# Staging of the first |W2| blocks, the order of norm and |L1| sums in group 1, and the last layernorm in a two-layer recurrent kernel

### Which function is being tuned?

```python
xn = layernorm(x)
s  = L0_attn(xn, ...)                  # shift-mix, norm, k and v, scan over time, output map
h  = gelu(xn @ tern(W1).T + b1)        # tern(w) = clip(round(w / mean|w|), -1, 1)
g  = silu(h @ tern(W2).T + b2)
x  = x + s * g
xn = layernorm(x)
xq = round(xn * 127 / max|xn|) / (127 / max|xn|)      # for each token
dt = clip(softplus(xq @ q(W_dt).T + b_dt), .001, 1)   # q: ternary, scaled by mean|w|
b, c = clip(xq @ q(W_x).T + b_x, -5, 5) in halves
alpha = exp(clip(dt * A, -10, 0)); prefix = cumprod(alpha)
y  = prefix * cumsum(dt * b / shift(prefix)) * tanh(c)
g  = silu(xn @ (tern(weight).T * mean|weight|))
x  = x + y * g
```

### What does the change do?

Three edits. The first nine |W2| blocks go through buffers 0 to 2 only. In group 1's FFN, VectorE and ScalarE take the norm's steps of block p ahead of the |L1| sums of block p. The last layernorm (group 3) is replaced: all four tiles of 128 tokens are transposed into the eight PSUM banks, VectorE takes the mean, variance, largest and least value of each from there, the quantisation scales of all four tiles are worked out together, ScalarE makes scaled and normed copies from PSUM, and these go back through TensorE into the same banks, evacuated by ScalarE (normed) and VectorE (quantised). VectorE's epilogue of the last two columns comes ahead of the L1 tail of group 2 there.

```diff
@@ -96,6 +96,13 @@
         x1n = (at("x1n0", YT, [128, D], F32), at("x1n1", YT + 4 * 2048, [128, D], F32))
         xn1t = at("xn1tok", YT + 2 * 2048, [128, D], BF16)
         qt = at("qtok", YT + 3 * 2048, [128, D], BF16)
+
+        LG = G - 1
+        xsl = [at("xsl%d" % k, Y + 4096 * k, [128, D], F32) for k in range(2)]
+        xnl = [at("xnl%d" % k, ZU + 4096 * k, [128, D], BF16) for k in range(2)]
+        ql = [at("ql%d" % k, ZU + 4096 * (2 + k), [128, D], BF16) for k in range(2)]
+        dgl = at("diagl", ZU + 4096 * 4, [128, GW], F32)
+        lst = at("lnsmall", ZU + 4096 * 5, [128, 64], F32)
         xr = [at("xring%d" % k, YX + 2048 * k, [128, GW], F32) for k in range(3)]
         sg = [at("sgate%d" % k, YX + 3 * 2048 + 2048 * k, [128, GW], F32) for k in range(2)]
         rrow = at("rhorow", YX + 5 * 2048, [128, GW], F32)
@@ -177,6 +184,9 @@
         s_t1, s_n1, s_n2, s_amx = sem("ln2_tr"), sem("ln2_norm"), sem("ln2_norm_bf"), sem("ln2_amax")
         s_q1, s_q2, s_dg, s_rho = sem("q_round"), sem("q_bf"), sem("rho_diag"), sem("rho_mm")
         s_t2, s_t3, s_e2, s_e3, s_rrow = sem("xn1_tr"), sem("q_tr"), sem("xn1_evac"), sem("q_evac"), sem("rho_row")
+        s_tl, s_stl, s_rsl, s_scl, s_dgl = sem("last_tr"), sem("last_stat"), sem("last_rstd"), sem("last_scalars"), sem("last_diag")
+        s_xsl, s_xnl, s_ql, s_tf, s_tq = sem("last_scaled"), sem("last_norm"), sem("last_q"), sem("last_norm_tr"), sem("last_q_tr")
+        s_bf, s_bq, s_rhl = sem("last_norm_back"), sem("last_q_back"), sem("last_rho")
         s_l1 = sem("l1_mm")
         s_z, s_bt, s_ct, s_E, s_dA = sem("z_out"), sem("b_out"), sem("c_out"), sem("e_held"), sem("dta")
         s_ez, s_ln, s_alp, s_tanh, s_gate = sem("exp_z"), sem("dt_made"), sem("alpha"), sem("tanh_c"), sem("gate")
@@ -190,7 +200,7 @@
         KEEP, KEEP1 = 6, 10
         SLOT = {}
         for i in range(J):
-            SLOT["a2", i] = (0, 1, 2, 5, 6, 7)[i % 6]
+            SLOT["a2", i] = i % 3 if i < 9 else (0, 1, 2, 5, 6, 7)[i % 6]
         for T in range(KEEP, J):
             SLOT["t2", T] = (3, 4, 2, 0, 1)[(T - KEEP) % 5]
         for i in range(32 - KEEP1):
@@ -512,9 +522,39 @@
                     ffn2(g, c)
                 omm(g, 6, 6)
                 omm(g, 7, 7)
-            for p in range(J):
-                ln2_at(G - 1, p)
-            e.wait_ge(s_e3, 4 * G)
+
+            e.wait_ge(s_gate, LG * DC)
+            e.wait_ge(s_silu, G * DC)
+            e.wait_ge(s_t, G * DC)
+            e.wait_ge(s_cast, G * DC)
+            for tt in range(TT):
+                for c in range(DC):
+                    m = e.matmul(ps[:, 1024 * tt + 128 * c:1024 * tt + 128 * (c + 1)], X[LG][:, c, tt * 128:(tt + 1) * 128], identb[:],
+                                 start=True, stop=True)
+                m.then_inc(s_tl, 1)
+
+            def last_back(tt, q):
+                e.wait_ge(s_xsl, tt + 1)
+                if q:
+                    e.wait_ge(s_bf, tt + 1)
+                    e.wait_ge(s_ql, tt + 1)
+                else:
+                    e.wait_ge(s_xnl, tt + 1)
+                src = (ql if q else xnl)[tt % 2]
+                for c in range(DC):
+                    m = e.matmul(ps[:, 1024 * tt + 128 * c:1024 * tt + 128 * (c + 1)], src[:, c * 128:(c + 1) * 128], identb[:],
+                                 start=True, stop=True)
+                m.then_inc(s_tq if q else s_tf, 1)
+
+            last_back(0, False)
+            for tt in range(1, TT):
+                last_back(tt, False)
+                last_back(tt - 1, True)
+                if tt == 2:
+                    e.wait_ge(s_bq, 1)
+                    e.matmul(bank(0), onesf[:], dgl[:], start=True, stop=True)._wait_ge(s_dgl, 1).then_inc(s_rhl, 1)
+            last_back(TT - 1, True)
+            e.wait_ge(s_bq, TT)
             e.wait_ge(s_rrow, G)
             for c in range(DC):
                 l1(G - 1, c)
@@ -802,20 +842,76 @@
                 e.reciprocal(scl[:, 18:21], scl[:, 10:13])._wait_ge(s_c, m).then_inc(s_scd, 1)
 
             rec_n = 0
+            def last_norm():
+                for tt in range(TT):
+                    e.bn_stats(bst[:, 12 * tt:12 * tt + 6], bank(2 * tt))._wait_ge(s_tl, tt + 1)
+                    n = dv(e.bn_stats(bst[:, 12 * tt + 6:12 * tt + 12], bank(2 * tt + 1)))
+                    e.tensor_reduce(amx[:, tt:tt + 1], pair(2 * tt), AxX, Alu.max)
+                    e.wait_ge(s_c, n)
+                    m = e.bn_aggr(mv[:, 2 * tt:2 * tt + 2], bst[:, 12 * tt:12 * tt + 12])
+                    m.then_inc(s_stl, 1)
+                    n = dv(e.tensor_reduce(amx[:, 4 + tt:5 + tt], pair(2 * tt), AxX, Alu.min))
+                mean, big, least = mv.rearrange("p (k two) -> p k two", two=2)[:, :, 0], amx[:, 0:4], amx[:, 4:8]
+                am, rec, sr, sb, nm = [amx[:, 8:12], amx[:, 12:16], lst[:, 0:4], lst[:, 4:8], rs4[:, 4:8]]
+
+                e.wait_ge(s_stl, TT)
+                e.wait_ge(s_c, n)
+                n = dv(e.tensor_sub(big, big, mean))
+                n2 = dv(e.tensor_sub(least, mean, least))
+                e.wait_ge(s_c, n2)
+                n = dv(e.tensor_max(am, big, least))
+                e.wait_ge(s_rsl, 2)
+                n3 = dv(e.scalar_tensor_tensor(nm, mean, -1.0, rs4[:, 0:4], Alu.mult, Alu.mult))
+                e.wait_ge(s_c, n)
+                n = dv(e.tensor_mul(am, am, rs4[:, 0:4]))
+                e.wait_ge(s_c, n)
+                n = dv(e.tensor_scalar(am, am, 1e-5, None, Alu.max))
+                e.wait_ge(s_c, n)
+                n = dv(e.reciprocal(rec, am))
+                e.wait_ge(s_c, n)
+                n = dv(e.tensor_scalar(rec, rec, 127.0, None, Alu.mult))
+                e.wait_ge(s_c, n)
+                e.tensor_mul(sr, rec, rs4[:, 0:4])
+                e.tensor_mul(sb, rec, nm).then_inc(s_scl, 1)
+                n = dv(e.tensor_scalar(am, am, 1.0 / 127.0, None, Alu.mult))
+                e.wait_ge(s_c, n)
+                for tt in range(TT):
+                    m = e.tensor_scalar(dgl[:, 128 * tt:128 * (tt + 1)], identf[:], am[:, tt:tt + 1], None, Alu.mult)
+                m.then_inc(s_dgl, 1)
+
+            def last_quant(tt):
+                if tt >= 2:
+                    e.wait_ge(s_tq, tt - 1)
+                e.tensor_scalar(ql[tt % 2][:], xsl[tt % 2][:], M23, M23, Alu.add, Alu.subtract)._wait_ge(s_xsl, tt + 1).then_inc(s_ql, 1)
+
+            def last_q_back(tt):
+                e.tensor_copy(X[QS[LG]][:, :, tt * 128:(tt + 1) * 128], pair(2 * tt).rearrange("p (c t) -> p c t", t=128))._wait_ge(
+                    s_tq, tt + 1).then_inc(s_bq, 1)
+
             for g in range(1, G + 1):
-                for p in range(J):
+                if g == G:
+                    ep(LG, 6, 6)
+                    ep(LG, 7, 7)
+                    l1_tail(LG - 1, DC - 1, rec_n)
+                    last_norm()
+                    last_quant(0)
+                    for tt in range(1, TT):
+                        last_quant(tt)
+                        last_q_back(tt - 1)
+                    last_q_back(TT - 1)
+                for p in range(J if g < G else 0):
                     if g > 1:
                         if p == 0:
                             l1_tail(g - 2, DC - 1, rec_n)
-                        if g <= G and p == 1:
+                        if p == 1:
                             ep(g - 1, 6, 6)
-                        if g <= G and p == 2:
+                        if p == 2:
                             ep(g - 1, 7, 7)
+                    ln2_at(g - 1, p)
                     if g == 1:
                         for i in abs_at(p):
                             if not act_abs(i):
                                 absw(l1_col(l1_block(i)), ("a1", i), s_absd)
-                    ln2_at(g - 1, p)
                     if g == 1 and p == SCALE_P:
                         l1_scale()
                     if g == 1 and p > SCALE_P:
@@ -1017,25 +1113,55 @@
                     cast(0, c - 2)
             cast(0, 6)
             cast(0, 7)
+            def last_scaled(tt):
+                if tt >= 2:
+                    e.wait_ge(s_ql, tt - 1)
+                e.activation(xsl[tt % 2][:], pair(2 * tt), Act.Identity, scale=lst[:, tt:tt + 1], bias=lst[:, 4 + tt:5 + tt])._wait_ge(
+                    s_scl, 1).then_inc(s_xsl, 1)
+
+            def last_normed(tt):
+                if tt >= 2:
+                    e.wait_ge(s_tf, tt - 1)
+                e.activation(xnl[tt % 2][:], pair(2 * tt), Act.Identity, scale=rs4[:, tt:tt + 1], bias=rs4[:, 4 + tt:5 + tt]).then_inc(s_xnl, 1)
+
+            def last_norm_back(tt):
+                e.activation(X[LG][:, :, tt * 128:(tt + 1) * 128], pair(2 * tt).rearrange("p (c t) -> p c t", t=128), Act.Copy)._wait_ge(
+                    s_tf, tt + 1).then_inc(s_bf, 1)
+
             for g in range(1, G + 1):
-                for p in range(J):
+                if g == G:
+                    for c in (5, 6, 7):
```

(22 more changed lines are left out.)

### What does the profiler show before the change?

How to read it: one execution, slowest core, us unless ns; L and a number is a source line. 1 busy time by engine, 2 the same in 40 slices (tenths; PEclk the granted TensorE clock), 3 DMA queues, 4 the chain that set the end, 5 groups by cost and what they waited for, 6 DMA issues and landing times.

```text
span 1019.4 us, 11936 instructions; the slowest of 8 cores (1008.0 to 1019.4 us)
## 1 busy us (share of the span) xinstructions
PE 815.6 (80%) x3974; PEld 383.1 (38%) x3974; DVE 677.9 (66%) x1142; ACT 651.1 (64%) x829; POOL 94.6 (9%) x118
## 2 busy tenths in 40 slices
PE   1476569899796899887999999989999996467760
PEld 1352224444243444333454444435444442333220
DVE  5747659833785288979431688873248989539994
ACT  5678768956686767666495545648745455546651
POOL 0024400010200000111100001120000111000000
PEclk9999879999898999999899999989999998569895
DMA  8994149689977136663400112340002223001111
GB/s 236 350 343 141 62 126 329 217 273 306 288 247 207 43 72 151 127 167 73 114 1 1 11 26 58 62 94 1 2 1 31 49 45 68 26 1 19 23 21 21
DMA packets 41739, 112.93 MB, mean 111 GB/s; under 512 B 4240, under 2 KB 19344, under 8 KB 40400
## 3 DMA queue, kind: packets, MB, share of 16 engines
q1 hardware_dynamic: 31664, 84.91, 26.9%
q0 software_dynamic: 10016, 27.27, 13.6%
HBM read 94.34 MB, written 17.83 MB: 110 GB/s over the span
## 4 chain that ended last, share of the span: by engine, by line
PE 43%; issue 21%; ACT 17%; DMA 7%; DVE 6%; SPq 2%; POOL 1%; DVEq 0%; ACTq 0%; POOLq 0%
PE ps L384 14%; PE ps L420 12%; PE ps L394 10%; PE ps L482 3%; DMA stage<-w2p 3%; DMA w1f<-w1p 2%; ACT stage L920 2%; ACT hq L926 2%; ACT absdump L855 1%; SPq L272 1%; DMA w1f<-l1p 1%; ACT x1n L986 1%; DMA stage<-l1p 1%; ACT xslot L994 1%; ACT w1f L920 1%
## 5 line engine op out<-in xcount | busy, mean ns | idle before, releaser
L420 PE MATMUL ps<-xslot,l1q 128*128 128x512 bf16 x1024 | 235.9, 389 | 40.4 <-ACT l_gt L1055 21.2
L384 PE MATMUL ps<-xslot,w1q 128*128 128x512 bf16 x1024 | 246.0, 396 | 16.1 <-DVE w1q L656 8.6
L394 PE MATMUL ps<-hq,w2q 128*128 128x512 bf16 x768 | 170.5, 380 | 0.0
L420 PEld LDWEIGHTS ps<-xslot,l1q 128*128 128x128 fp8e4 x1024 | 99.6, 100 | 170.4 <-issue 61.8
L384 PEld LDWEIGHTS ps<-xslot,w1q 128*128 128x128 fp8e4 x1024 | 100.6, 101 | 138.9 <-issue 45.6
L926 ACT ACTIVATE hq<-ps,vp 128x512 bf16<-128x512 f32 x128 | 87.7, 693 | 68.1 <-PE ps L384 67.8
L394 PEld LDWEIGHTS ps<-hq,w2q 128*128 128x128 fp8e4 x768 | 75.4, 98 | 91.6 <-issue 1.6
L1048 ACT ACTIVATE l_al<-l_al 128x512 f32<-128x512 f32 x32 | 20.2, 630 | 123.2 <-DVE l_al L705 123.2
L1089 POOL DMA_DIRECT2D outT<-l_c x32 | 28.2, 881 | 586.8 <-DVE l_c L739 586.8
L920 ACT ACTIVATE stage<-stage,scl 128x1024 int32<-128x1024 f32 x51 | 57.3, 1142 | 21.6 <-DMA stage<-w2p 18.5
L694 DVE SCALAR_TENSOR_TENSOR l_z<-ps,scl,rhorow 128x512 f32<-128x512 f32 x32 | 23.8, 743 | 58.5 <-PE ps L420 58.5
(11 more groups left out here) (174 smaller groups left out, 1262.0 us busy)
## 6 DMA issues: line engine op xcount, KB each, us to landing
stage<-w2p SPq DMA_DIRECT2D x58, 512.0 KB, 6.6
w1f<-w1p SPq DMA_DIRECT2D x8, 2048.0 KB, 39.5
w1f<-l1p SPq DMA_DIRECT2D x29, 512.0 KB, 10.5
stage<-l1p SPq DMA_DIRECT2D x25, 512.0 KB, 6.0
outT<-l_c POOLq DMA_DIRECT2D x33, 256.0 KB, 5.0
xtile<-x SPq DMA_DIRECT2D x16, 512.0 KB, 15.4
xring<-xT POOLq DMA_DIRECT2D x27, 256.0 KB, 4.2
outT<-xring POOLq DMA_DIRECT2D x27, 256.0 KB, 3.6
```

The costliest lines, as they stand in the source:

```text
L384: m = e.matmul(bank(b), w1q[p][:, c * 128:(c + 1) * 128], X[g][:, c, :], start=(c == 0), stop=(c == DC - 1))
L394: m = e.matmul(bank(b), w2q[j][:, c * 128:(c + 1) * 128], hq[j][:], start=(j == 0), stop=(j == J - 1))
L420: m = e.matmul(bank(w), l1q[4 * c + w][:, d * 128:(d + 1) * 128], src[:, d, :], start=(d == 0), stop=(d == DC - 1))
```

### How fast was the old version?

| what | us |
|---|---|
| median of 3 runs | 1023.09 (1020.71 to 1023.82) |
| the profiled execution | 1020.95 |
| its span on the slowest core | 1019.4 (all cores 1008.0 to 1019.4) |
| TensorE matmuls busy | 815.6 (80%) |
| VectorE busy | 677.9 (66%) |
| ScalarE busy | 651.1 (64%) |
| GpSimd busy | 94.6 (9%) |

### What happened to the run time?

The kernel now needs 1.2% less time.

The kernel with the change takes 1010.13 us in the median of 4 runs, 0.9876 of before (95% interval 0.9857 to 0.9895). All ratios of this document compare only executions in which no die was slowed by a lower granted clock, while the medians are of all executions. The profiled execution took 1009.71 us; its slowest core is core 0 with a span of 1008.2 us. The page of before showed core 2, so lines of after are taken from core 2 where they are set against lines of before.

The account below looks back on a forecast made before the run. The prediction held the kernel bound by chains where the change acts, not by engine throughput. Its terms, 6.5, 3.5 and 6.5 us, summed to 16.5 off 1023.1, giving about 1007 us, range 1001 to 1014.

Parts of the forecast that it names:

- Last norm: Group 3's layernorm: statistics and reductions 15 us, scalars 2, ScalarE's passes 14, last transposes and copy 2.5; 6.5 us gained.
- the statistics were to begin about 1.2 us earlier than before: Last layernorm: VectorE's statistics and reductions run from about 867 to 882 us; before, statistics began just before 868.84.
- The strongest case for the other side: Last norm: PSUM reductions take twice 1.22 us, costing 10 us; ring and group 1 loads return the rest: 1024 us; slower 0.03.
- Norm's steps ahead of the |L1| sums: Group 1's FFN: TensorE's 4.06 us wait for a rounded tile goes, some returns as later load waits; 3.5 us gained.
- Three buffers for the first nine |W2| blocks: Group 0's FFN, W1 clips: 9.4 us idle from held loads; each buffer turn holds a load and sum, so 6.5 us gained.
- The sum: Whole kernel: the three parts total 16.5 us, all on the path, taking 1023.1 to about 1007 us.

### Why was the prediction right in direction and range, and where its sum was off?

The forecast was 1007 us, faster, between 1001 and 1014; measured were 1010.1 us, 0.9876 of before. Main cause of the gain: waiting taken off the path in three stages. In the means of eight cores the last norm (from the last output matmul of layer 0 to group 3's first L1 matmul) fell from 46.9 to 40.6 us, group 1's FFN (from group 0's last epilogue add to the first L1 matmul) from 79.2 to 75.3, and the W1 stage (from W1's scale to W2's) from 74.3 to 71.8.

- **Last norm, forecast 6.5 us, measured 6.3.** The sum went by durations of single instructions in the old norm (statistics 0.68 us, reduction 1.22, ScalarE's pass 1.2). In the trace the new reductions take 1.17 to 1.21 us out of PSUM and the passes about 1.2, statistics to scalars took 16.6 us where 17 were counted, and the rest 15.8 where 16.5 were. One step failed and was made up for by these: the statistics were to begin about 1.2 us earlier than before (867 us against 868.2), for which no reason was given, and from the last output matmul they began 0.4 us later (8.2 against 7.8 in the mean of the cores). With this edit alone the stage took 41.0 us and the kernel 0.9956 of before (0.9929 to 0.9984). The strongest case for the other side, reductions at twice the price out of PSUM, did not occur.
- **Norm's steps ahead of the |L1| sums, forecast 3.5 us, measured 3.9.** The step was that TensorE waits 4.06 us for a rounding that stands in VectorE's queue behind a sum, which itself waits for a load, and that this wait goes with the new order. It is gone on all eight cores. Its price was in part luck: 4.06 us is the largest of the eight cores, and the mean was 1.7. The stage lost 2.0 us of TensorE's waits in all and 1.8 us of the busy time of its instructions, which the forecast did not count. With this order alone the stage took 74.9 us instead of 79.2, and the kernel 0.9956 (0.9930 to 0.9981). A program-ordered queue turned VectorE's wait for a load into one of TensorE, and the order alone undid it.
- **Three buffers for the first nine |W2| blocks, forecast 6.5 us, measured 2.5: this term failed.** From the clip of W1 block 3 to that of block 8 took 18.1 us, 9.4 more than five clips need, and the step was that all of the 9.4 "come from loads held behind the attention's last output". That was about half the cause. The other half are GpSimd's three loads of x, 256 KB each, which start at that same output: each cause removed alone shortened the stage, by 2.1 and by 3.0 us. With the new buffers |W2| blocks 3 to 5 were there in time, but the load of block 6 was issued beside those loads and took 10.5 us to land, and VectorE stood 5.53 us for it (core 2). With the x loads moved behind the 24th W2 clip, and nothing else, the same load landed in 6.4 us, the wait was 1.50 us, and the stage took 67.8 us in the mean of the cores: 6.5 us under before, the size forecast for the buffers alone. With the x loads moved but the old buffers it took 71.3.
- How the DMA engines share out is told by the Trainium skill, "DMA: Bandwidth & Descriptors", section "Queues, rings and completion order": an engine takes turns between the queues that have work for it, packet by packet. The trace agrees as far as it goes, since the load of |W2| block 6 took 10.5 us with loads of both queues in flight and 6.4 with those of one queue alone (core 2); the turns themselves no run here shows.
- **The sum.** 2.5 + 3.9 + 6.3 = 12.7 us against 16.5 forecast and 13.0 measured between the medians; the 4 us of the buffers are the difference. The range held since it allowed for one part falling short.

The two epilogue columns that now come ahead of the L1 tail were not tried by themselves, but the trace shows what they brought. The first transpose comes 4.8 us after the last output matmul instead of 6.7, yet the first statistic no earlier, since VectorE waits 2.0 us in the mean for the last load of x, which before had landed under the tail's work, and then does the tail.

What stays open: what the new order is worth on VectorE and on ScalarE alone, and how much of the 1.8 us of busy time in group 1's FFN is TensorE's clock. Of the 4.1 us that the loads of x add to the landing on core 2, their own 768 KB at the 231 GB/s that the DMA engines moved from 137 to 148 us account for 3.4 us (an estimate from these two numbers); what the rest is was not followed further.

### What carries over to other kernels?

When a wait has one visible releaser, look at what else starts at the same event before you book the whole idle time to it: here the output that freed three buffers also started three loads of no urgency, and the edit that removed the first cause met the second at full length. Transfers that are needed late should not be issued where an engine waits for others, and when they are moved, their new neighbours must be checked: the 4.0 us gained in one stage cost 2.4 in the next, which waited for loads too. A wait read on one core is no price for the stage: the 4.06 us of the profiled core were 1.7 in the mean of eight. In in-order engine queues, put the step that other engines wait for ahead of the step that itself waits for a load.

### What did the runs show of the hardware that was not expected?

The 512 KB load of |W2| block 6 took 10.5 us from issue to landing beside three loads of 256 KB from GpSimd's queue, and 6.4 us with these moved away (core 2; 9.2 and 4.9 us in the mean of the eight cores). In the changed kernel, from 137 to 148 us (core 2), the DMA engines were busy to 0.90 and moved 231 GB/s; with the x loads away the corresponding 11 us (139 to 150) showed a share of 0.84 and 237 GB/s (the last two columns):

```profile
137.00:148.00 11.00, 7.91 (x31) 3.17 (x29) 4.58 (x7) 7.17 (x9) 1.69 (x2) 0.89 0.90 231
```

```profile
139.00:150.00 11.00, 10.12 (x40) 4.03 (x38) 8.41 (x10) 7.71 (x9) 0.00 (x0) 0.87 0.84 237
```

The rate is about the same with and without them; what the loads of x take, the waited-for loads lose. By queue (packets, MB, share of the 16 engines' time; q1 is the weight loads' queue, q0 GpSimd's), first with the loads of x, then without:

```profile
q1 hardware_dynamic: 473, 1.75, 47.8%
q0 software_dynamic: 236, 0.78, 42.3%
```

```profile
q1 hardware_dynamic: 704, 2.60, 84.1%
```

A long landing by itself is no sign of a second queue: with the loads of x moved away, a weight load issued at 144.78 us (core 2), behind five of its own queue that had not landed, took 10.5 us as well.
